# Token rows loaded after two gathers, first weights in pieces, identity matmuls between tables, layer-3 fill last in a turn

**Trace summary.** The page is one execution under the profiler, slowest core; times in us unless marked ns, Lnnn a source line. Parts: engine busy times, 40 slices in busy tenths (PEclk is TensorE's granted clock), DMA queues, the critical chain, the costliest instruction groups (busy, mean ns, idle before and its releaser), DMA issues.

```text
span 542.6 us, 13017 instructions
## 1 busy us (share of the span) xinstructions
PE 484.9 (89%) x3905; PEld 457.8 (84%) x3906; DVE 314.5 (58%) x488; ACT 308.9 (57%) x592; POOL 207.4 (38%) x351
## 2 busy tenths in 40 slices
PE   7938599999999999999999999999999999984364
PEld 2217499999999999999999999999999999983353
DVE  4698555476436744764377443853774763344876
ACT  5735564475457744854577446844874754448332
POOL 5000424445434445444344454533444443331300
PEclk9968599999999999999999999999999999996568
DMA  8579518215111231151112311151111157442218
GB/s 276 223 249 305 184 39 316 66 49 198 44 48 39 75 157 48 48 193 58 39 39 77 155 54 43 48 203 39 39 39 45 52 150 238 138 118 95 77 39 272
DMA packets 27872, 62.55 MB, mean 115 GB/s; under 512 B 3024, under 2 KB 19920, under 8 KB 26576
## 3 DMA queue, kind: packets, MB, share of 16 engines
q1 hardware_dynamic: 20384, 42.03, 22.1%
q0 software_dynamic: 6912, 18.88, 10.8%
q10 hardware_dynamic: 560, 1.44, 1.0%
HBM read 44.78 MB, written 13.37 MB: 107 GB/s over the span
## 4 chain that ended last, share of the span: by engine, by line
PE 78%; DVE 8%; DMA 6%; ACT 3%; issue 2%; POOLq 1%; SPq 1%; POOL 0%; DVEq 0%; ACTq 0%
PE bank L1120 19%; PE bank L1124 18%; PE bank L1121 18%; PE bank L1147 7%; PE bank L1149 6%; PE bank L1148 6%; DMA stage<-in_w 3%; PE bank L1132 3%; DVE room L1003 2%; DMA rows<-in_x,take_row 1%; DMA stage<-pair_rows 1%; POOLq L53 1%; SPq L343 1%; ACT stage L648 1%; PE bank L1204 1%
## 5 line engine op out<-in xcount | busy, mean ns | idle before, releaser
L599 ACT ACTIVATE bank<-bank,packed_sb 128x256 f32<-128x256 f32 x280 | 113.1, 443 | 148.6 <-PE bank L1124 135.8
L1120 PE MATMUL bank<-h1T_rounded,ring 128*128 128x256 f32 x560 | 139.1, 282 | 0.9 <-DVE h1T_rest L907 0.9
L1121 PE MATMUL bank<-h1T_rounded,ring 128*128 128x256 f32 x560 | 139.0, 281 | 0.0
L907 DVE TENSOR_TENSOR h2T_rest<-bank,h2T_rounded 128x512 fp32r<-128x512 f32 x70 | 47.0, 688 | 102.8 <-ACT h2T_rounded L602 102.8
L1120 PEld LDWEIGHTS bank<-h1T_rounded,ring 128*128 128x128 f32 x560 | 105.4, 188 | 1.3 <-issue 1.3
L1121 PEld LDWEIGHTS bank<-h1T_rounded,ring 128*128 128x128 f32 x560 | 105.4, 188 | 0.0
L496 POOL DMA_INDIRECT pair_rows<-y_both,put_now x70 | 76.0, 1085 | 60.3 <-DVE y_both L932 39.3
L1147 PE MATMUL bank<-ring,h2T_rounded 128*128 128x256 f32 (+1 forms) x280 | 83.0, 297 | 7.5 <-issue 7.5
L1124 PE MATMUL bank<-h1T_rest,ring 128*128 128x256 f32 x560 | 89.3, 281 | 0.0
L480 POOL DMA_INDIRECT rows<-in_x,take_now x72 | 71.3, 990 | 41.2 <-POOL take_now L476 30.2
L679 DVE TENSOR_TENSOR ring<-stage,ring (+1 forms) x60 | 69.7, 1221 | 21.8 <-ACT ring L539 21.8
(11 more groups left out here) (209 smaller groups left out, 702.8 us busy)
## 6 DMA issues: line engine op xcount, KB each, us to landing
stage<-in_w SPq DMA_DIRECT2D x8, 2048.0 KB, 8.2
slot<-in_xT SPq DMA_DIRECT2D x8, 512.0 KB, 9.2
ring<-ring SPq DMA_DIRECT2D x1, 4096.0 KB, 18.0
room<-in_x SPq DMA_DIRECT2D x8, 512.0 KB, 11.0
room<-pair_rows SPq DMA_DIRECT2D x4, 1024.0 KB, 5.5
stage<-pair_rows SPq DMA_DIRECT2D x4, 1024.0 KB, 5.4
out<-room SPq DMA_DIRECT2D x8, 512.0 KB, 3.7
rows<-in_x,take_now POOLq DMA_INDIRECT x72
```

The source lines that it names most:

```text
L599: last = nc.scalar.activation(part, part, ACT.Relu, bias=bias[:, bass.ds(e * MK + (2 * b + m), 1)])
L907: V.tensor_tensor(dst[1][:, col], psum[b][:, :], dst[0][:, col].bitcast(F32), ALU.subtract).then_inc(ready, 1)
L1120: PE.matmul(dst, rounded, part, start=(k == 0), stop=False)
L1121: PE.matmul(dst, rest, part, start=False, stop=False)
```

**Timings so far.**

| What | Value |
|---|---|
| median time | 543.56 us |
| profiled execution: its own time | 544.54 us |
| profiled execution: span | 542.6 us |
| PE busy in the span | 484.9 us (89%) |
| DVE, ACT, POOL busy | 314.5, 308.9, 207.4 us |
| 42 to 55 us: granted TensorE clock, DMA share | 0.89, 0.91 |
| 55 to 68 us: granted TensorE clock, DMA share | 0.51, 0.52 |
| 68 to 82 us: granted TensorE clock, DMA share | 0.97, 0.16 |
| 180 to 500 us: PE busy, granted clock | 308.96 of 320.00 us, 0.99 |
| token rows (`room<-in_x`), issue to landing, median | 11.0 us |

**Computes.**

```python
xn = rms_w * (x * jax.lax.rsqrt(var + EPS))
gate = xn @ wg_W + wg_b + (genre_embed @ gg_W + gg_b)
topk_w, topk_i = jax.lax.top_k(jax.nn.softmax(gate, axis=-1), 2)
cw = jnp.sum(jax.nn.one_hot(topk_i, E) * topk_w[..., None], axis=-2)
h1 = jax.nn.relu(jnp.einsum('bsh,ehm->bsem', x, W1) + b1)
h2 = jax.nn.relu(jnp.einsum('bsem,emn->bsen', h1, W2) + b2)
out_e = jnp.einsum('bsen,enh->bseh', h2, W3) + b3
y = jnp.einsum('bseh,bse->bsh', out_e, cw)
...
q_weight = jnp.sign(weight) * (jnp.abs(weight) > 0.5 * w_scale)
i_scale = jnp.max(jnp.abs(y)) / 127.0
q_input = jnp.clip(jnp.round(y / i_scale), -128.0, 127.0)
x + jnp.einsum('bsk,ok->bso', q_input, q_weight) * w_scale * i_scale + bias
```

**Change tried.** The first expert's weights come as four loads, one behind each of the last four `x_feat` groups, and ScalarE waits for one piece at a time. The loads of the token rows move behind the landing of the first two tiles' gathers and get a semaphore for each group. TensorE runs 16 identity matmuls behind `tables(0)` and 6 behind `tables(1)`. In a turn with fill pieces, the layer-3 piece is rounded and split after the hidden layer 2 instead of before it. `keep_busy(n)` issues n matmuls of the 128x128 f32 identity with itself.

```diff
--- before.py
+++ after.py
@@ -232,12 +232,13 @@
         ffn_in = sem("ffn_in")
         bias_in = sem("bias_in")
         feat_in = [sem(f"feat_in{n}") for n in range(NX)]
-        tok_in = sem("tok_in")
+        tok_in = [sem(f"tok_in{n}") for n in range(NX)]
         squares_done, squares_added = sem("squares_done"), sem("squares_added")
         sums_rounded, sums_ready = sem("sums_rounded"), sem("sums_ready")
         gateT_done, gateT_copied, gateT_turned = sem("gateT_done"), sem("gateT_copied"), sem("gateT_turned")
         first_ready, first_done = sem("first_ready"), sem("first_done")
         side_copied = sem("side_copied")
+        piece_in = [sem(f"piece_in{n}") for n in range(EC)]
         expert_in = [sem(f"expert_in{n}") for n in range(2)]
         slots_ready = sem("slots_ready")
         in_tile_ready, tokens_ready = sem("in_tile_ready"), sem("tokens_ready")
@@ -342,25 +343,26 @@
             for g in range(NX):
                 sp.dma_start(x_feat[:, :, g * TG:(g + 1) * TG],
                              xT[:, g * TG:(g + 1) * TG].rearrange("(k p) t -> p k t", p=P)).then_inc(feat_in[g], 16)
+                if g >= NX - EC:
+                    piece = g - (NX - EC)
+                    sp.dma_start(raw_chunk(piece), w[:, piece * CH:(piece + 1) * CH]).then_inc(piece_in[piece], 16)
 
             def load_expert(e, slot):
                 sp.dma_start(stage[:, slot * WE:(slot + 1) * WE], w[:, bass.ds(e * WE, WE)]).then_inc(expert_in[slot], 16)
 
-            load_expert(0, 0)
-            sp.wait_ge(expert_in[0], 16)
-            sp.sem_inc(raw_ready, FILL)
             sp.wait_ge(gateT_turned, NX)
             sp.wait_ge(chunks_done, EC)
             sp.dma_start(ring[:, SLOT:2 * SLOT].bitcast(F32), ring[:, 0:SLOT].bitcast(F32)).then_inc(side_copied, 16)
+            sp.wait_ge(side_copied, 16)
+            sp.sem_inc(raw_ready, FILL)
+            sp.sem_inc(chunks_rounded, EC)
+            sp.sem_inc(chunks_done, EC)
+            for h in range(2):
+                sp.wait_ge(gathered[h], 32)
             for g in range(NX):
                 sp.dma_start(x_tok[:, g * GC * H:(g + 1) * GC * H].rearrange("p (c h) -> p c h", c=GC),
-                             x[g * TG:(g + 1) * TG, :].rearrange("(c p) h -> p c h", p=P)).then_inc(tok_in, 16)
-            sp.wait_ge(side_copied, 16)
-            sp.sem_inc(chunks_rounded, EC)
-            sp.sem_inc(chunks_done, EC)
+                             x[g * TG:(g + 1) * TG, :].rearrange("(c p) h -> p c h", p=P)).then_inc(tok_in[g], 16)
             sp.wait_ge(put_ready, 1)
-            for h in range(2):
-                sp.wait_ge(gathered[h], 32)
             load_expert(1, 1)
             sp.wait_ge(expert_in[1], 16)
             sp.sem_inc(raw_ready, FILL)
@@ -368,7 +370,7 @@
                 for slot in range(2):
                     sp.wait_ge(chunks_done, turn * 2 * FILL + (slot - 1) * FILL)
                     load_expert(2 * turn + slot, slot)
-                    sp.wait_ge(expert_in[slot], 16 * turn + 16)
+                    sp.wait_ge(expert_in[slot], 16 * turn + 16 * slot)
                     sp.sem_inc(raw_ready, FILL)
 
             def wait_scatters(col):
@@ -507,15 +509,19 @@
                 if isinstance(tile, int) and n == 0:
                     pool.wait_ge(take_ready, 1)
                     pool.wait_ge(ffn_in, 32)
-                    pool.wait_ge(tok_in, 16 * NX)
                 if not last:
                     gather(tile, n + 2)
+                if isinstance(tile, int) and n == 0:
+                    pool.wait_ge(tok_in[0], 16)
                 if n < FULL:
                     add_bias(tile, n)
                 if isinstance(tile, int) and n == 1:
                     pool.wait_ge(put_ready, 1)
                 if later(tile, n, 1):
                     scatter(tile, n - 1)
+                if isinstance(tile, int) and n == 1:
+                    for g in range(1, NX):
+                        pool.wait_ge(tok_in[g], 16)
 
             turns(pool, turn)
 
@@ -567,7 +573,7 @@
                 if g >= 2:
                     copy_gates(g - 2)
                 if 5 <= g < 5 + EC:
-                    act.wait_ge(raw_ready, EC)
+                    act.wait_ge(piece_in[g - 5], 16)
                     round_chunk(g - 5, 0)
 
             act.dma_start(b3_b[:, :], b3.rearrange("e m -> (e m)").partition_broadcast(P)).then_inc(bias_in, 16)
@@ -601,36 +607,35 @@
                     act.wait_ge(biased, 2 * i + b + 1)
                     nc.scalar.activation(dst[:, b * 2 * TW:(b + 1) * 2 * TW], psum[b][:, :], ACT.Copy).then_inc(ready, 1)
 
-            def fill_some(tile, n):
-
+            def turn(tile, n, last=False):
+                if last:
+                    return
                 i = tile + n
-                if isinstance(tile, int) and n == 0:
+                fills = not (isinstance(tile, int) and n == 0)
+                if fills:
+                    if isinstance(tile, int) and n == 1:
+                        act.wait_ge(paced, 1)
+                    done = act.value_load(pace_i[0:1, bass.ds(i, 1)], min_val=EC, max_val=FILL * E)
+                    goal = act.value_load(pace_i[0:1, bass.ds(i + 1, 1)], min_val=EC, max_val=FILL * E)
+                    w3_from = act.value_load(pace_w2[0:1, bass.ds(i + 1, 1)], min_val=EC - W3_PIECES,
+                                             max_val=FILL * E - W3_PIECES)
+                e = expert(tile, n)
+                hidden(tile, n, e, p_l1, b1_col, l1_done, h1_biased, h1T[0], h1T_rounded)
+                if fills:
+                    with act.If(done < goal):
+                        with act.Fori(done, w3_from) as piece:
+                            act.wait_ge(raw_ready, piece + 1)
+                            round_chunk(piece, 1 - n % 2)
+                else:
                     act.wait_ge(logits_ready, 1)
                     nc.scalar.activation(prob[:, :], prob[:, :], ACT.Exp).then_inc(exp_done, 1)
-                    return
-                done = act.value_load(pace_i[0:1, bass.ds(i, 1)], min_val=EC, max_val=FILL * E)
-                goal = act.value_load(pace_i[0:1, bass.ds(i + 1, 1)], min_val=EC, max_val=FILL * E)
-                w3_from = act.value_load(pace_w2[0:1, bass.ds(i + 1, 1)], min_val=EC - W3_PIECES,
-                                         max_val=FILL * E - W3_PIECES)
-                with act.If(done < goal):
-                    with act.Fori(done, w3_from) as piece:
-                        act.wait_ge(raw_ready, piece + 1)
-                        round_chunk(piece, 1 - n % 2)
-                    if later(tile, n, 1):
+                hidden(tile, n, e, p_l2, b2_col, l2_done, h2_biased, h2T[0], h2T_rounded)
+                if fills:
+                    with act.If(done < goal):
                         act.wait_ge(l3_done, i)
-                    with act.Fori(w3_from, goal) as piece:
-                        act.wait_ge(raw_ready, piece + 1)
-                        round_chunk(piece, 1 - n % 2)
-
-            def turn(tile, n, last=False):
-                if isinstance(tile, int) and n == 1:
-                    act.wait_ge(paced, 1)
-                if not last:
-                    e = expert(tile, n)
-                    hidden(tile, n, e, p_l1, b1_col, l1_done, h1_biased, h1T[0], h1T_rounded)
-                    fill_some(tile, n)
-                    e = expert(tile, n)
-                    hidden(tile, n, e, p_l2, b2_col, l2_done, h2_biased, h2T[0], h2T_rounded)
+                        with act.Fori(w3_from, goal) as piece:
+                            act.wait_ge(raw_ready, piece + 1)
+                            round_chunk(piece, 1 - n % 2)
 
             turns(act, turn)
 
@@ -907,12 +912,9 @@
                     V.tensor_tensor(dst[1][:, col], psum[b][:, :], dst[0][:, col].bitcast(F32),
                                     ALU.subtract).then_inc(ready, 1)
 
-            def split_some(tile, n):
-                i = tile + n
-                done = dve.value_load(pace_i[0:1, bass.ds(i, 1)], min_val=EC, max_val=FILL * E)
-                goal = dve.value_load(pace_i[0:1, bass.ds(i + 1, 1)], min_val=EC, max_val=FILL * E)
+            def split_some(n, done, goal, first, end):
                 with dve.If(done < goal):
-                    with dve.Fori(done, goal) as piece:
+                    with dve.Fori(first, end) as piece:
                         dve.wait_ge(chunks_rounded, piece + 1)
                         split(piece, 1 - n % 2)
 
@@ -935,6 +937,13 @@
                                 ALU.add).then_inc(y_ready, 1)
 
             def turn(tile, n, last=False):
+                fills = later(tile, n, 1) and not last
+                i = tile + n
+                if fills:
+                    done = dve.value_load(pace_i[0:1, bass.ds(i, 1)], min_val=EC, max_val=FILL * E)
+                    goal = dve.value_load(pace_i[0:1, bass.ds(i + 1, 1)], min_val=EC, max_val=FILL * E)
```

(10 more changed lines are left out.)

**Effect.** Slower: a run takes 11.8% more time than it did.

The changed kernel takes 606.71 us, the median of four runs (604.02 to 611.78), beside 542.97 us for the kernel before. The ratio is 1.118, with a 95% interval of 1.114 to 1.122: some 64 us slower, where 539.0 us was forecast from 543.56, the median that was known then. The profiled execution took 609.06 us, with a span of 607.1 us.

A forecast was written before the change was run, and what follows sets the result against it. TensorE was taken to bound the kernel from about 80 us, so only the start would gain: 1.6 + 1.0 + 2.4 - 0.5 = 4.5 us, giving 539.0 us, range 536.3 to 541.8.

The forecast's parts named there:

- The step that failed: Turns from about 80 us: TensorE's idle time waits for no fill piece, so moving the layer-3 piece gives nothing.
- First weights in pieces: Start, ScalarE's first rounding: it no longer stands 1.59 us for the whole expert, so the chain gains 1.6 us.
- Gather and table: Start, second table and transposes: gather lands sooner without token rows, six identity matmuls take back about 0.9; gain 1.0 us.
- Clock of the first layer 1: First tile's layer 1: 16 identity matmuls fill most of TensorE's idle time, so near full clock; gain 2.4 us.
- Token rows beside the third tile's gather: Third tile's gather: 4 MB of token rows now run beside it, its transposes follow without a gap; 0.5 us taken back.
- The forecast's other case: Start: if the clock stays low, 1.6 us of the gain is left and the time is 542 us.

**Why the prediction was wrong.**

**The main cause.** The change moved register reads of ScalarE and VectorE from a place where these engines wait anyway to one where TensorE comes to wait for them: between the hidden layer 2 of one tile and the hidden layer 1 of the next. TensorE's layer 2 waits for the last step of the hidden layer 1, VectorE's subtraction (`h1T_rest`, the layer-1 rest). In the plain turns of the kernel before (11.83 or 11.84 us) that rest ended 0.31 to 0.71 us before layer 2 began, by turns some 0.33 and some 0.70, and three more reads of some 0.6 us each came in front of it. One such turn (start us, us, what; the rest ends at 202.91):

```profile
202.22 0.69 DVE L907 TENSOR_TENSOR h1T_rest<-bank,h1T_rounded 128x512 fp32r<-128x512 f32 x1 [0.64 <-ACT h1T_rounded L602]
```

```profile
203.62 0.28 PE L1120 MATMUL bank<-h1T_rounded,ring 128*128 128x256 f32 x1
```

The changed kernel waited 54.6 us at that point, in 34 waits. The kernel before with nothing but ScalarE's three reads moved ahead went from 543.86 to 589.15 us. The changed kernel with ScalarE's reads moved back went from 606.71 to 554.15, and with VectorE's moved back too to 542.15.

**The step that failed.** The prediction said that TensorE waits for no fill piece in the turns, so putting the layer-3 piece last gives nothing, and that all the rest acts before the first tiles. So it put the turns at nothing. Of the piece itself that was nearly right: with the changed start and all reads behind layer 1 the kernel with the piece last took 542.15 us, and 540.90 with the turn as it was. But the step took the diff for a moved piece and priced the work only. The same lines move three `value_load` of ScalarE to the top of the turn, and two of VectorE with a third, new one, and these were not priced at all. They cost 64.6 us (606.71 against 542.15). That TensorE waited for no fill piece says nothing of how much room the chain from layer 1 over ScalarE and VectorE to layer 2 had. The trace of before showed it: with the one read that was there, ScalarE stood 0.20 to 0.22 or 0.57 to 0.59 us in front of the hidden layer 1 of a plain turn, and behind the longer stand only some 0.33 us were left.

**How 63 us come together**, by the medians of kernels that differ in one thing each: the start alone took 543.86 to 540.90 (3.0 less), the layer-3 piece last 542.15 (1.3 more, not clear of noise), VectorE's reads at the top 554.15 (12.0 more), ScalarE's reads at the top 606.71 (52.6 more). ScalarE's reads cost 45.3 us without the rest of the change, so some 7 us come from both together; the dips of the clock, below, are of that size.

**Why VectorE's reads cost less.** In plain turns they cost nothing: with ScalarE's reads back and VectorE's at the top, such turns took 11.83 us, as before. Only where the layer-3 piece is split behind the hidden layer 2 can the reads not begin early. There the split started at 127.58 us, the reads began right behind its start (127.77) and ended at 129.7, 0.9 us after the split itself (128.81), and the layer-1 rest came behind them.

**The clock took a further part.** Six of the 32 turns of the changed kernel took 15.44 to 15.87 us, and in these six alone the granted clock was under 1.00. Two turns with the same work, from transposes to transposes, beside the stretch in which the clock falls in the first of them (columns: PE, PEld, DVE, ACT and POOL busy, granted clock, DMA share, GB/s):

```profile
117.19:133.06 15.87, 13.69 (x102) 13.49 (x101) 9.47 (x11) 9.54 (x16) 7.39 (x9) 0.89 0.10 33
187.53:201.44 13.91, 12.10 (x103) 11.90 (x102) 9.37 (x11) 9.54 (x16) 7.41 (x9) 1.00 0.12 38
```

```profile
122.80:127.00 4.20, 4.18 (x22) 4.18 (x23) 3.68 (x5) 2.23 (x3) 1.41 (x4) 0.59 0.11 31
```

TensorE stood 2.18 us for the layer-1 rest up to 122.82, ran the first matmuls of layer 2 at full clock (1.00 up to 123.30), and then a part of it at the lower of its two levels, 1.2 GHz (granted clock 0.50 from 123.50 to 126.50 us). A stand of 2.15 us in another turn, up to 207.03, was followed by a clock of 1.00 (207 to 213 us). The six dips followed stands of 1.83 to 2.18 us, and nine other stands of 1.80 to 2.17 us were not followed by one, so it stays open what decides. The six turns have 13.5 to 13.7 us of busy TensorE, the others 12.1 to 12.2: about 9 us in all, an estimate, are lost to the clock, on top of the waits of 54.6 us. In the profiled execution with nothing but ScalarE's reads moved ahead, one of the 32 turns had such a dip (15.47 us, 0.89), and in that of the changed kernel with ScalarE's reads moved back none. Five more dips of some 1.5 us are about the 7 us that come from both engines' reads together. That fits, but it counts single executions, and no run takes the dips alone away. The Trainium skill, "TensorE: Matmul & The Clock Gate", section "What's actually happening", knows two clocks only, 1.2 and 2.4 GHz. The trace agrees: the granted clock was 0.50 of full speed in the dip, with matmul starts 0.21 us apart, and they were 0.12 us apart behind it.

**The start, step by step.**

- First weights in pieces, forecast 1.6 us: the first rounding came at 20.54 us instead of 22.10, but ScalarE's square root of the means, which follows the whole stage, at 31.75 instead of 32.59. Of 1.56 us, 0.84 were left there; ScalarE stood 0.67 us for TensorE's gates (its row at 28.82 us), which had not held it at that point before. VectorE had the input of the second table ready 0.86 us earlier (56.57 against 57.43), but the table began only 0.20 us earlier (57.29 against 57.49): the 16 identity matmuls, meant to fill most of TensorE's 4.44 idle us, took some 5.0 and outlasted VectorE.
- Gather and table, forecast 1.0 us: from the start of the second table to layer 1 of the first tile it took 4.26 us instead of 5.63, so 1.37 us. The gather had its end on the chain before and held the transposes for 1.39 us; now nothing waits for it, and no DMA engine is busy from 56 to 60 us. What holds the transposes are the six identity matmuls, 1.41 us of the chain where 0.9 were forecast. The forecast let the gather of before run beside the copy of one ring side as well, but that copy had landed by some 51 us (18.0 us from its issue at 32.54), and the 6.33 us began at 54.45.
- Clock of the first layer 1, forecast 2.4 us: 2.93 us instead of 5.26, so 2.33 us, at a granted clock of 1.00 instead of 0.52. The identity matmuls went before it (0.50 from 53 to 55 us, 1.00 from 56 on). No run leaves them out alone, so what they give and what they hold up is told from the trace.
- Token rows beside the third tile's gather, forecast 0.5 us back: too small. With the turn as before and the rest of the change, the lead was 3.99 us at the second tile's transposes (65.91 against 69.90), 1.98 at the third's, which waited 1.69 us for their gather, and 0.76 at the fourth's, with a granted clock of 0.88 in the turn between. So about 3.2 us were given back in this execution, the slowest of its kernel. With the same start and all reads behind layer 1 it was 1.0 us (the lead was 4.89 and then 3.90), so the amount differs from one execution to another.

The whole start is worth 3.0 us (0.9937, 0.9912 to 0.9962), where 4.5 were forecast, and the turns took more than twenty times that. With the turn left as before, 540.90 us would have lain inside the forecast range, 536.3 to 541.8, with terms that missed on both sides. The forecast's other case, that 1.6 us are left if the clock stays low, does not follow from its own terms: 1.6 + 1.0 - 0.5 is 2.1.

**What to carry to other kernels.**

Read a diff for the instructions that move along, not only for the work that it names: a register read hoisted to the top of a loop body is an instruction of its engine, in order, and stands in front of whatever comes next. Where an engine's chain (here layer 1, ScalarE, VectorE, layer 2) closes within a microsecond of the bottleneck's next need, measure that slack from the two ends in the trace, in more than one turn (here it was some 0.33 and 0.70 us by turns), before moving anything into it. Reads belong where the engine waits anyway, and a value that is needed early can be read a turn ahead in such a place; that last form was not tried here. Filler work on the bottleneck engine is work too: here the identity matmuls ran past the point where the data were ready.

**What the hardware showed that was not expected.**

- A read of a register from SBUF held its engine's next instruction for some 0.6 us (0.28 us of load, 0.15 us of register work, the rest between them), and four in a row left ScalarE idle for 2.24 us. They run beside the instruction ahead of them: on ScalarE the first began at 214.12 us, under an instruction that ran from 213.96 for 0.60 us, and on VectorE at 127.77, under one that ran to 128.81. With one read moved ahead a turn cost 0.31 us more, and each further one 0.51 us: the slack of some 0.33 to 0.70 us was eaten once, and then nearly the whole read shows.
- An engine that is 51% busy (ScalarE) held up each turn. Its busy time was 312.0 us, and 308.9 before; register reads do not count as busy, so the page's first part does not show them, and only the chain (ACTq 13%) and "issue" do.
- A stand of TensorE of 2.18 us in a turn that was busy otherwise was followed by a granted clock of 0.59 over the next 4.2 us, and one of 2.15 us in another turn was not. Each of the six turns with a dip had about 1.5 us more of busy TensorE. The executions of the changed kernel differ the same way: 604.02 and 604.36 us at a mean granted clock of 0.955 and 0.952, 609.06 and 611.78 at 0.942 and 0.939.
